# A mixture-of-experts kernel with an FP8 feed-forward tail: the last four experts taken half by half, and the end of the second half cut in pieces

## The diff under test

The last four experts (4 to 7) are taken half by half: units 8 to 11 are these experts on half 0, units 12 to 15 on half 1, so half 0 is complete with unit 11 (`FIRST_END`). Four slots hold the split weights, and GpSimd makes all splits before its work on the scales. The FP8 chain of half 0 is put into rounds 13 and 14, and its matmuls and its scaling ahead of the last unit. The last unit's second layer comes in two parts, with the third layer of unit 14 between them; its second part is read and multiplied on in two pieces of 256 tokens, each with a bank of its own. The six small vector steps that make the FP8 kernel move from round 8 to round 12. In the cut: `e % SLOTS` takes the place of `e % 2` for all split weights.

```diff
@@ -40,7 +40,11 @@
     out_tokens = out.rearrange("b (q t) h -> (b q) t h", t=T)
 
 
-    UNITS = [(s // 2, s % 2) for s in range(U - 4)] + [(E - 2, 0), (E - 1, 0), (E - 2, 1), (E - 1, 1)]
+
+    LATE = E // 2
+    UNITS = [(s // 2, s % 2) for s in range(U - 2 * LATE)] + [(E - LATE + i, h) for h in range(2) for i in range(LATE)]
+
+    FIRST_END = U - LATE - 1
 
...
@@ -78,9 +82,12 @@
         ident = sb("ident", [P, P], F32)
 
 
+        SLOTS = LATE
         w_raw = [sb("w1_raw", [P, 2, 1, M], F32), sb("w2_raw", [P, 2, MT, M], F32), sb("w3_raw", [P, 2, MT, H], F32)]
-        w_hi = [sb("w1_hi", [P, 2, 1, M], F32R), sb("w2_hi", [P, 2, MT, M], F32R), sb("w3_hi", [P, 2, MT, H], F32R)]
-        w_lo = [sb("w1_lo", [P, 2, 1, M], F32R), sb("w2_lo", [P, 2, MT, M], F32R), sb("w3_lo", [P, 2, MT, H], F32R)]
+        w_hi = [sb("w1_hi", [P, SLOTS, 1, M], F32R), sb("w2_hi", [P, SLOTS, MT, M], F32R),
+                sb("w3_hi", [P, SLOTS, MT, H], F32R)]
+        w_lo = [sb("w1_lo", [P, SLOTS, 1, M], F32R), sb("w2_lo", [P, SLOTS, MT, M], F32R),
+                sb("w3_lo", [P, SLOTS, MT, H], F32R)]
 
         bias_rows = sb("bias_rows", [NB + E, P], F32)
...
 
+        last_y = {0: y[(U - 1) % RING], CUT: y[U % RING]}
+        LAST_PARTS = ((0, 0, N), (1, 0, CUT), (1, CUT, N))
...
             def split(l, e):
 
                 pool.wait_ge(w_loaded[l][e % 2], (e // 2 + 1) * 16)
-                if e >= 2:
-                    s = last_use(e - 2)
+                if e >= SLOTS:
+                    s = last_use(e - SLOTS)
                     used, count = ((z1_ready, MT * (s + 1)), (z2_ready, MT * (s + 1)), (l3_done, s + 1))[l]
                     pool.wait_ge(used, count)
-                pool.tensor_copy(w_hi[l][:, e % 2, :, :], w_raw[l][:, e % 2, :, :]).then_inc(w_hi_ready[l], 1)
+                pool.tensor_copy(w_hi[l][:, e % SLOTS, :, :], w_raw[l][:, e % 2, :, :]).then_inc(w_hi_ready[l], 1)
                 low_part(l, e)
 
...
-            for l, e in SPLITS[:4]:
+            for l, e in SPLITS:
                 split(l, e)
...
-            for l, e in SPLITS[4:]:
-                split(l, e)
-
             pool.wait_ge(qr_ready, 1)
             pool.tensor_tensor(q_s[:, 0, :], q_v[:, 0, :], q_r[:, 0, :], ALU.add).then_inc(qs_ready, 1)
...
@@ -435,40 +442,49 @@
             relu1(2)
             relu2(1)
             high2(1)
+
+            def nan_marks(h, c0, c1, n):
+
+                act.wait_ge(qv_ready if h == 0 else piece_chain[n - 1], 1 if h == 0 else QUOTIENT)
+                act.activation(nan_q[:, h, c0:c1], q_v[:, h, c0:c1], ACT.Copy, scale=BF16_OVERFLOW).then_inc(nan_ready[h], 1)
+
+            def scaled_result(h, c0, c1, n):
+                act.wait_ge(y_ps[h], n)
+                act.activation(y_bf[:, h, c0:c1], y_bank[h, c0][:, 0:c1 - c0], ACT.Copy, scale=s_both[:, 0:1])\
+                    .then_inc(y_bf_ready[h], 1)
+
             for s in range(2, U - 1):
                 relu1(s + 1)
+                if s == FIRST_END + 2:
+                    act.wait_ge(scales_ready, 2)
+                    act.wait_ge(cond_ready, 1)
+                    act.activation(q_a[:, 0, :], cond_out[:, 0, :], ACT.Copy, scale=inv_lo[:, 0:1]).then_inc(qa_ready, 1)
+                if s == FIRST_END + 3:
+                    nan_marks(*PIECES[0])
                 relu2(s)
                 high2(s)
-
-            def nan_marks(h, c0, c1, n):
-
-                act.wait_ge(qv_ready if h == 0 else piece_chain[n - 1], 1 if h == 0 else QUOTIENT)
-                act.activation(nan_q[:, h, c0:c1], q_v[:, h, c0:c1], ACT.Copy, scale=BF16_OVERFLOW).then_inc(nan_ready[h], 1)
-
-            act.wait_ge(scales_ready, 2)
-            act.wait_ge(cond_ready, 1)
-            act.activation(q_a[:, 0, :], cond_out[:, 0, :], ACT.Copy, scale=inv_lo[:, 0:1]).then_inc(qa_ready, 1)
+            scaled_result(*PIECES[0])
+
 
             s = U - 1
             e, slot = UNITS[s][0], s % 2
             act.wait_ge(h2_lo_ready, s - 1)
             act.wait_ge(l3_done, s - 1)
-            for m in range(MT):
+            for m, c0, c1 in LAST_PARTS:
                 act.wait_ge(z2_ready, s * MT + m + 1)
-                act.activation(h2_hi[:, slot, m, :], z2[m][:, :], ACT.Relu, bias=bias_col(2, e, m)).then_inc(late_hi_ready, 1)
-                act.activation(h2[:, slot, m, :], z2[m][:, :], ACT.Relu, bias=bias_col(2, e, m)).then_inc(h2_ready, 1)
-
-            nan_marks(*PIECES[0])
+                act.activation(h2_hi[:, slot, m, c0:c1], z2[m][:, c0:c1], ACT.Relu, bias=bias_col(2, e, m))\
+                    .then_inc(late_hi_ready, 1)
+                act.activation(h2[:, slot, m, c0:c1], z2[m][:, c0:c1], ACT.Relu, bias=bias_col(2, e, m))\
+                    .then_inc(h2_ready, 1)
+
             for h, c0, c1, n in PIECES[1:]:
                 act.wait_ge(piece_chain[n - 1], MIXED)
                 act.activation(q_a[:, h, c0:c1], cond_out[:, h, c0:c1], ACT.Copy, scale=inv_lo[:, 0:1])\
                     .then_inc(piece_chain[n - 1], 1)
             for piece in PIECES[1:]:
                 nan_marks(*piece)
-            for h, c0, c1, n in PIECES:
-                act.wait_ge(y_ps[h], n)
-                act.activation(y_bf[:, h, c0:c1], y_bank[h, c0][:, 0:c1 - c0], ACT.Copy, scale=s_both[:, 0:1])\
-                    .then_inc(y_bf_ready[h], 1)
+            for piece in PIECES[1:]:
+                scaled_result(*piece)
 
...
@@ -505,7 +521,11 @@
                 e, h = UNITS[s]
                 dve.wait_ge(l3_done, s + 1)
                 dve.wait_ge(cw_bc_loaded[e], 16)
-                wait(dve, summed, s - 3)
+
+                if s - 2 == FIRST_END:
+                    dve.wait_ge(cond_ready, 1)
+                else:
+                    wait(dve, summed, s - 3 if s - 2 < FIRST_END else s - 4)
                 to = mixed_sum[:, h, :] if e == 0 else part[:, s % 2, :]
                 dve.scalar_tensor_tensor(to, y[s % RING][:, :], bias_col(3, e, 0), cw_bc[:, e, h * N:(h + 1) * N],
                                          ALU.add, ALU.mult).then_inc(mixed, 1)
...
@@ -610,14 +629,20 @@
 
             MIXES = {2: [], 3: [], 4: [0], 5: [1, 2], 6: [3, 4], 7: [5]}
             for s in range(2, U - 1):
+                if s == FIRST_END + 2:
+
+                    mix(FIRST_END)
+                    add(FIRST_END, cond_out[:, 0, :], cond_ready)
                 h1_low(s + 1)
                 units = MIXES.get(s, [s - 2])
-                for r in units:
-                    mix(r)
+                if s != FIRST_END + 2:
+                    for r in units:
+                        mix(r)
                 h2_low(s)
-                for r in units:
-                    add(r)
-                if s == 8:
+                if s != FIRST_END + 2:
+                    for r in units:
+                        add(r)
+                if s == FIRST_END + 1:
...
+                if s == FIRST_END + 2:
+                    dve.wait_ge(scales_ready, 1)
+                    dve.wait_ge(cond_ready, 1)
+                    dve.wait_ge(qa_ready, 1)
+                    quotient(cond_out[:, 0, :], q_a[:, 0, :], q_v[:, 0, :], 0).then_inc(qv_ready, 1)
+                    dve.wait_ge(qv_ready, 1)
+                    exponent(q_v[:, 0, :], q_m[:, 0, :]).then_inc(qm_ready, 1)
+                    dve.wait_ge(qm_ready, 1)
+                    rounder(q_m[:, 0, :], q_r[:, 0, :]).then_inc(qr_ready, 1)
+
+            def last_low(i):
+
+                slot = (U - 1) % 2
+                m, c0, c1 = LAST_PARTS[i]
+                dve.wait_ge(h2_ready, (U - 1) * MT + i + 1)
+                dve.wait_ge(late_hi_ready, i + 1)
+                dve.tensor_tensor(h2_lo[:, slot, m, c0:c1], h2[:, slot, m, c0:c1], h2_hi[:, slot, m, c0:c1].bitcast(F32),
+                                  ALU.subtract).then_inc(late_lo_ready, 1)
 
             mix(U - 3)
-            add(U - 3, cond_out[:, 0, :], cond_ready)
-
-            def last_low(m):
-
-                slot = (U - 1) % 2
-                dve.wait_ge(h2_ready, (U - 1) * MT + m + 1)
-                dve.wait_ge(late_hi_ready, m + 1)
-                dve.tensor_tensor(h2_lo[:, slot, m, :], h2[:, slot, m, :], h2_hi[:, slot, m, :].bitcast(F32),
-                                  ALU.subtract).then_inc(late_lo_ready, 1)
-
-            dve.wait_ge(scales_ready, 1)
-            dve.wait_ge(cond_ready, 1)
-            dve.wait_ge(qa_ready, 1)
-            quotient(cond_out[:, 0, :], q_a[:, 0, :], q_v[:, 0, :], 0).then_inc(qv_ready, 1)
-            dve.wait_ge(qv_ready, 1)
-            exponent(q_v[:, 0, :], q_m[:, 0, :]).then_inc(qm_ready, 1)
+            add(U - 3)
             last_low(0)
-            dve.wait_ge(qm_ready, 1)
-            rounder(q_m[:, 0, :], q_r[:, 0, :]).then_inc(qr_ready, 1)
-            last_low(1)
             mix(U - 2)
             add(U - 2)
+            last_low(1)
+            last_low(2)
...
-            dve.wait_ge(l3_done, U)
             dve.wait_ge(summed, U - 4)
```

(102 more changed lines are left out.)

## What the kernel has to compute

```python
xn   = rms_w * (x * rsqrt(mean(x * x) + eps))            # x: 1024 tokens of 128 features
gate = softmax(xn @ wg_W + wg_b + genre @ gg_W + gg_b)   # 8 experts
cw   = gate weights of the two best experts, else 0
h1   = relu(x @ W1[e] + b1[e])                            # 128 -> 256, for each expert e
h2   = relu(h1 @ W2[e] + b2[e])                           # 256 -> 256
cond = sum over e of cw[e] * (h2 @ W3[e] + b3[e])         # 256 -> 128
xq   = float8_e4m3(bfloat16(cond) / input_scale)
kq   = float8_e4m3(kernel / kernel_scale)
out  = x + (bfloat16((xq @ kq) * input_scale * kernel_scale) + ffn_bias)
```

## Where the time went without the edit

| what | value |
|---|---|
| time, median of 3 (lowest to highest) | 116.2 us (116.02 to 116.24) |
| profiled execution: time, span of its instructions | 115.98 us, 114.2 us |
| busy share PE, VectorE (DVE), ScalarE (ACT), GpSimd (POOL) | 88%, 77%, 73%, 56% |
| chain that ended last, by engine | PE 67%, DVE 22%, ACT 5%, issue 4% |
| mean granted TensorE clock | 0.957 |
| FP8 steps of half 0 on VectorE: quotient, exponent, rounder | 0.75, 0.43, 0.42 us |
| mix and add of one unit without contention | 0.75, 0.68 us |

### One profiled run, no edit

How to read it: one execution, slowest core, us unless ns; L and a number is a source line. 1 busy time by engine, 2 the same in 40 slices (tenths; PEclk the granted TensorE clock), 3 DMA queues, 4 the chain that set the end, 5 groups by cost and what they waited for, 6 DMA issues and landing times.

```text
span 114.2 us, 1429 instructions
## 1 busy us (share of the span) xinstructions
PE 100.8 (88%) x439; PEld 77.7 (68%) x439; DVE 88.0 (77%) x130; ACT 83.9 (73%) x115; POOL 64.5 (56%) x86
## 2 busy tenths in 40 slices
PE   5899999799999999999999999999999999672130
PEld 2567886588888888888888888888888888422020
DVE  1499999794444669999787999986768667699961
ACT  4369699957978888888888888888888882561630
POOL 7749349998889999830755297624070000046280
PEclk9999999999999999999999999999999999997555
DMA  3568202314980028362030394000000000000005
GB/s 115 128 195 231 99 0 64 119 18 149 334 298 3 3 95 259 108 212 69 0 92 0 129 290 178 0 0 0 0 6 0 0 0 0 0 0 0 0 0 184
DMA packets 8471, 9.64 MB, mean 84 GB/s; under 512 B 1633, under 2 KB 7049, under 8 KB 8465
## 3 DMA queue, kind: packets, MB, share of 16 engines
q1 hardware_dynamic: 8336, 9.56, 26.2%
q0 software_dynamic: 128, 0.00, 0.1%
HBM read 9.01 MB, written 0.56 MB: 84 GB/s over the span
## 4 chain that ended last, share of the span: by engine, by line
PE 67%; DVE 22%; ACT 5%; issue 4%; DVEq 0%; ACTq 0%
PE z L732 11%; PE z L731 11%; PE z L730 11%; PE z L715 5%; PE z L716 5%; PE z L719 5%; PE y L762 3%; PE y L764 3%; PE y L763 3%; PE misc L762 2%; PE misc L764 2%; PE misc L763 2%; PE z L700 2%; DVE h_lo L494 2%; DVE x_tok L693 2%
## 5 line engine op out<-in xcount | busy, mean ns | idle before, releaser
L319 POOL TENSOR_TENSOR w_lo<-w_raw,w_hi 128x256 fp32r<-128x256 f32 (+1 forms) x23 | 28.5, 1243 | 6.7 <-ACT w_hi L395 5.1
L500 DVE TENSOR_TENSOR h_lo<-h,h_hi 128x1024 fp32r<-128x1024 f32 x15 | 22.0, 1464 | 9.2 <-ACT h_hi L418 9.1
L494 DVE TENSOR_TENSOR h_lo<-h,h_hi 128x1024 fp32r<-128x1024 f32 x16 | 21.5, 1345 | 7.1 <-ACT h_hi L405 7.1
L329 POOL CAST w_hi<-w_raw 128x256 fp32r<-128x256 f32 (+1 forms) x19 | 16.8, 883 | 18.0 <-PE misc L764 7.2
L412 ACT ACTIVATE h<-z,bias_cols 128x512 f32<-128x512 f32 x30 | 20.2, 680 | 7.7 <-PE z L732 7.0
L402 ACT ACTIVATE h<-z,bias_cols 128x512 f32<-128x512 f32 x32 | 20.8, 686 | 4.5 <-PE z L719 4.5
L732 PE MATMUL z<-h_lo,w_hi 128*128 128x512 f32 x56 | 22.3, 398 | 0.0
L731 PE MATMUL z<-h_hi,w_lo 128*128 128x512 f32 x56 | 22.2, 397 | 0.0
L730 PE MATMUL z<-h_hi,w_hi 128*128 128x512 f32 x56 | 22.2, 396 | 0.0
L405 ACT ACTIVATE h_hi<-h 128x1024 fp32r<-128x1024 f32 x16 | 17.0, 1062 | 0.5
L418 ACT ACTIVATE h_hi<-h 128x1024 fp32r<-128x1024 f32 x15 | 15.9, 1061 | 0.4
(11 more groups left out here) (145 smaller groups left out, 158.4 us busy)
## 6 DMA issues: line engine op xcount, KB each, us to landing
cw_bc<-cw_rows SPq DMA_DIRECT2D x8, 512.0 KB, 5.4
w_raw<-in_L_cond_W_dram SPq DMA_DIRECT2D x16, 128.0 KB, 3.1
w_raw<-in_L_cond_W_dram SPq DMA_DIRECT2D x8, 256.0 KB, 2.9
x_tok<-in_x_dram SPq DMA_DIRECT2D x2, 256.0 KB, 3.0
out_dram<-x_tok SPq DMA_DIRECT2D x1, 256.0 KB, 2.0
out_dram<-x_tok SPq DMA_DIRECT2D x2, 128.0 KB, 2.0
bias_rows<-in_L_cond_b_dram SPq DMA_DIRECT2D x2, 8.0 KB
k_raw<-in_L_ffn_kernel_dram SPq DMA_DIRECT2D x1, 32.0 KB, 3.0
```

Of the source, the lines that this page charges most:

```text
L319: pool.tensor_tensor(w_lo[l][:, e % 2, :, :], w_raw[l][:, e % 2, :, :], w_hi[l][:, e % 2, :, :].bitcast(F32), ALU.subtract).then_inc(w_lo_ ...
L494: dve.tensor_tensor(h1_lo[:, slot, :, :], h1[:, slot, :, :], h1_hi[:, slot, :, :].bitcast(F32), ALU.subtract).then_inc(h1_lo_ready, 1)
L500: dve.tensor_tensor(h2_lo[:, slot, :, :], h2[:, slot, :, :], h2_hi[:, slot, :, :].bitcast(F32), ALU.subtract).then_inc(h2_lo_ready, 1)
```

## Measured

Slower: a run takes 2.9% more time than it did.

The changed kernel takes 119.46 us (119.22 to 119.81) against 116.21 us: ratio 1.0286, 95% interval 1.0258 to 1.0314, so 3.3 us slower. Some executions of a kernel come out about 2 us longer than its others; the ratios leave them out.

The account below looks back on a forecast made before the run. TensorE bounds the kernel up to 94.4 us, then a chain over three engines. Half 1's quotient comes 1.6 us later (107.3 against 105.69), the tail gives back 0.8: +0.8 us, 117.0 us predicted, range 114.2 to 119.3.

Parts of the forecast that it names:

- The wait for GpSimd: TensorE, through with unit 13's third layer at 94.4 us, idles about 3.6 us until GpSimd's rounding of half 0 ends at 98.0.
- half 0's sum: Round 13: after VectorE's last addition of round 12, small steps, mix and add, half 0 is complete at 88.4 us.
- the rounder: Half 0's FP8 chain on VectorE, behind unit 13's low part (92.9 us): quotient, exponent and rounder end at 94.6 us.
- the two GpSimd steps: End of half 0's FP8 rounding, behind the rounder: 1.80 and 1.60 us on GpSimd, ending at 98.0 us.
- The clock: TensorE behind its gap: a lowered clock would make the loss somewhat more than +0.8 us; no size given.
- The sum: Whole kernel: 1.6 us lost up to half 1's quotient, 0.8 given back by the tail without GpSimd: +0.8 us.
- the stretch from the end of the last unit's second layer to half 1's quotient: Two pieces of relu, low part and matmul, then mix and add of both: from 103.1 to 107.3 us.
- The forecast's own terms, 98.0 + 0.8 + 4.2: TensorE after GpSimd's end at 98.0: 0.8 us for half 0, 4.2 for remaining layers; second layer complete at 103.1 us.
- The gain at the very end: Tail behind half 1's quotient: without GpSimd's additions beside the last ones, it gives back 0.8 us.
- The strongest other way: GpSimd's two steps run at 1.2 us each, gap shrinks to 1 us, time 114.3 us; chance of faster overall 0.30.
- the wait of ScalarE that was removed: Before the last unit's second layer is read, ScalarE stood 3.34 us for half 0's sum; the change takes this away.

## Looking back

### Why the prediction had the direction right and the size wrong

**The main cause.** The change put the FP8 matmuls of half 0 (the first 512 tokens) ahead of the last unit (the last expert on half 1) in TensorE's queue, which is served in order. They need a rounding that GpSimd ended only at 99.0 us; TensorE was through with what it could do before at 94.7 us and stood 4.3 us for it, though the input of the last unit's second layer, which came next in the queue, was there at 95.6 us. Then it ran the next ten matmuls at half the clock. With only these matmuls put back behind the last unit (and the scaling of their result with them) the kernel took 116.32 us instead of 119.46, within 0.2% of the 116.2 us before. So that placement is the whole loss; the gains and costs of the rest of the change cancel within 0.2%.

**The wait for GpSimd: right, but its end 1.1 us too early.** The prediction forecast that TensorE would stand 3.6 us, from 94.4 us until the rounding ended at 98.0; it stood 4.3 us, and half 0's matmuls came at 99.06. The terms ahead of GpSimd held: half 0's sum was forecast for 88.4 us and its scaling began at 88.65; the rounder was forecast to end at 94.6 and ended at 94.46. The failed term is the two GpSimd steps, carried over from the old place at 1.80 and 1.60 us: at the new place they took 2.18 and 2.20. Beside each of them VectorE worked on a subtraction of two tensors in SBUF (the memory of the kernel's `sb` tensors), and each GpSimd step ended 1.1 us after that subtraction did, about the 1.17 us that a GpSimd addition of this size takes with VectorE idle. In the kernel before it was the same, only with VectorE's instructions ending sooner after GpSimd's step began: they ended at 102.03 and 103.71 us, GpSimd's steps at 103.16 and 104.83. That VectorE is what lengthened the steps is read from these distances; no run took its work away. A step's duration beside another engine belongs to its place, not to the step.

**The clock: left out of the sum, and the largest miss.** For the clock the prediction said "somewhat more if the gap lowers TensorE's clock" and gave it no price. Behind the gap the granted clock was 0.50 from 99.0 to 104.4 us, and matmuls of 512 columns stood 0.43 us apart instead of 0.235: ten of these distances make 2.0 us. With the gap filled by 18 matmuls on zeros TensorE waited for the same rounding, the granted clock stayed at 1.00, and the kernel took 117.45 us: 2.0 us back. That the clock falls behind such a gap could have been read from the trace before: there too TensorE had hardly any work from 102.6 us, and the granted clock was 0.51 from 104.2 to 110 us (us from:to, length, busy us of PE, PEld, DVE, ACT, POOL, granted clock, DMA share, GB/s):

```profile
104.20:110.00 5.80, 2.14 (x15) 1.43 (x15) 4.69 (x16) 3.20 (x7) 2.81 (x3) 0.51 0.00 0
```

The Trainium skill, "TensorE: Matmul & The Clock Gate", Part 1, says that the clock has two levels, 1.2 and 2.4 GHz, and that activity releases the upper one; the run with the zeros agrees, since work that nobody reads kept the clock up.

**The sum.** Forecast +0.8 us; add 1.1 for GpSimd and 2.0 for the clock, and take off about 0.5 by which the stretch from the end of the last unit's second layer to half 1's quotient (the first VectorE step of its FP8 rounding) was shorter than forecast (109.97 - 106.3 = 3.7 us instead of 4.2): +3.4 against the measured +3.3. (The forecast's own terms, 98.0 + 0.8 + 4.2, make 103.0 and not the 103.1 written there.) The gain at the very end was sized well: 0.8 forecast, and the time from half 1's quotient to the last addition's end fell from 6.2 to 5.5 us, so by 0.7.

**The strongest other way** was that GpSimd's steps would be short and the time 114.3 us. They were longer. With those two steps done on VectorE the gap shrank from 4.3 to 1.2 us and the clock stayed up, but the kernel took 116.99 us, 0.7% above the kernel before. So a short gap, bought with 1.4 us more work on VectorE, makes no gain here.

**Where the gain of the rest went.** ScalarE no longer waits 3.34 us for half 0's sum ahead of the last relus, yet with half 0's matmuls put back the kernel is not faster than before: half 1's quotient begins at 105.71 us, before at 105.69. In that kernel TensorE waits three times for a low part (of the high and low part into which each float32 factor is split, the one that VectorE makes), 1.19, 0.54 and 0.99 us. The first of these, of the last unit's first layer, stands behind half 0's FP8 steps on ScalarE and VectorE and ends at 95.72 us, before the change at 93.39. The third stands in VectorE's queue for 0.9 us: VectorE has no idle time from 97.9 to 103.75 us, and one addition takes 1.78 us beside GpSimd's rounding where others take 0.69. With GpSimd's rounding cut to an eighth of its columns, that addition took 0.69 us and the kernel 0.6% less than the one before. So the wait of ScalarE that was removed is made up for by waits for VectorE; of the three only the last is shown by a run of its own, the others are read from the trace. That a version with all of half 0's work out of VectorE's and TensorE's way would be faster yet was not tried.

### What to carry to other kernels

Before work is moved ahead in a queue that is served in order, compare when its last input will be there with when the queue reaches it; work that is needed only at the end goes behind what others wait for: here that placement was worth 3.1 us. A gap of some microseconds in TensorE is to be priced twice, once as idle time and once as the slower matmuls that may follow: here 2.0 us of the loss of 3.3 were the second part. A step of GpSimd is to be priced with what VectorE does at its new time, and the other way round.

### What the runs showed of the hardware that was not expected

GpSimd and VectorE do not slow each other evenly here, they seem to take turns. A GpSimd addition of only 64 columns took 1.23 us beside a VectorE subtraction of two SBUF tensors, and ended 0.18 us after it; the next step of the same size, beside a VectorE instruction that reads one of its tensors from PSUM (the banks that the matmuls write), took 0.32 us. In the changed kernel a VectorE addition of two SBUF tensors that began at 97.80 us beside GpSimd's step ended at 99.55, 0.55 us after GpSimd's end at 99.00, where it takes 0.69 us alone. In the run with the last two rounding steps on VectorE, GpSimd's two final additions and two such instructions of VectorE, each begun before the last had ended, ended by turns at 98.81 (GpSimd), 99.89, 100.91 (GpSimd) and 101.46 us. A VectorE instruction with one tensor from PSUM kept its 0.74 us beside GpSimd's first rounding step. The Trainium skill, "GPSIMD Engine Reference", section 1 (Specifications), says that GpSimd shares its SBUF interfaces with VectorE and contends with instructions that have two SBUF inputs; the rows agree. That they take turns, instruction by instruction, is read from these few rows and was not measured by itself.
